# MLA layer with a rank-16 expert FFN on eight cores: projection order within a head, and TensorE transposes of the attention output

### What does this kernel compute?

```python
x = x + attn(layernorm(x))
x = x + ffn(layernorm(x))

def attn(hs):                       # T = 2048, 16 heads
    q = rmsnorm(hs @ q_a_w, q_a_ln_w) @ q_b_w           # 2048 -> 1536 -> 16 x (128 + 64)
    kv_raw = hs @ kv_a_w                                # 512 latent + 16 x 64 rope
    kv = rmsnorm(kv_raw[..., :512], kv_a_ln_w) @ kv_b_w # 16 x (128 k + 128 v)
    k = concat([kv[..., :128], k_rope]); v = kv[..., 128:]
    probs = softmax(causal(q @ k.T * scale))
    return (probs @ v).reshape(T, 16 * 128) @ o_w

def ffn(h):                         # 32 experts, rank 16
    g = normalised softmax(h @ Wr.T) on the top two
    hU = einsum('bth,shr->btsr', h, U)
    out = einsum('bts,btsr,srh->bth', g, hU, V)
    return out * (0.9 + 0.2 * (g @ sigmoid(attr @ Wa[0])))
```

### What does the change do?

The groups of a head run in another order: rope queries right behind the keys, and the `nq` sum behind three value groups in place of one; for the last head, which has no rope group, the first part stays. The pieces end at step 36 of the head before instead of 38. Scores of a head wait for its `qn`, `kn` and `qr` groups instead of `nq`. Three steps after a query block has ended, TensorE transposes its divided output in four 128x128 pieces into the PSUM bank that held it, and VectorE copies that to `A_ATT` (two buffers), from where it is stored, features first; the next block but one waits for this copy before it writes those banks. The output stage loads with a plain DMA. The weights of the last stage (`ow` 12 to 15, `wrt`, `ua`, `va`), which GpSimd's queue loaded all together at the start of the last head, are issued in three parts behind the mask of the last head's first, second and third query blocks.

```diff
--- before.py
+++ after.py
@@ -54,7 +54,8 @@
 L_QACC = 80896
 L_KVACC = 84992
 NP = 6
-NAT = 3
+NAT = 2
+A_ATT = 87168
 P_UA = 41984
 P_VA = 50176
 P_WR = 88576
@@ -100,8 +101,8 @@
         "kr_st0", "kr_st1", "kr_st2", "kr_st3",
         "wq0", "wq1", "wr0", "wr1", "wkv0", "wkv1", "kr_in0", "kr_in1",
         "set_rdy", "pj_pe", "pj_ev", "sq_rdy", "bp_rdy", "bl_act", "bs_act",
-        "bias_rdy", "s_pe", "exp_act", "mask_rdy", "pv_pe", "at_ev", "at_st0",
-        "at_st1", "at_st2", "o_pe", "x2_ev", "at_in0",
+        "bias_rdy", "s_pe", "exp_act", "mask_rdy", "pv_pe", "at_ev", "gt_pe",
+        "gt_ev", "at_st0", "at_st1", "o_pe", "x2_ev", "at_in0",
         "at_in1", "at_in2", "at_in3", "xr_in0", "xr_in1", "xr_in2", "xr_in3",
         "xr_in4", "out_st0", "out_st1", "out_st2", "out_st3", "out_st4",
         "l2_var", "l2_log", "l2_rstd", "h2_rdy", "t2_pe", "t2_ev", "hu_pe",
@@ -204,7 +205,7 @@
     qn = [("qn", h, t) for t in range(4)]
     v = [("v", h, t) for t in range(4)]
     nk, nq = [("nk", h, 0)], [("nq", h, 0)]
-    order = kn + qn[:1] + nk + qn[1:] + qr + v[:1] + nq + v[1:]
+    order = kn + qr + qn[:1] + nk + qn[1:] + v[:3] + nq + v[3:]
     size = {"kn": (4, 216), "qn": (12, 216), "qr": (12, 216), "v": (16, 57), "nk": (8, 110),
             "nq": (8, 110)}
     return [(kind, at, t, *size[kind]) for kind, at, t in order]
@@ -212,12 +213,26 @@
 
 GROUPS = [proj_groups(h) for h in range(NH)]
 G_BASE = [sum(len(g) for g in GROUPS[:h]) for h in range(NH + 1)]
-LAST_FILL = 38
+LAST_FILL = 36
+
+
+def ended(st):
+
+    if not 0 <= st < NS * NH:
+        return None
+    h, n = divmod(st, NS)
+    qg, j, _ = STEPS[n]
+    return 4 * h + qg if j == 4 * qg + 3 else None
 
 
 def place(h, kind):
 
     return G_BASE[h] + max(n for n, g in enumerate(GROUPS[h]) if g[0] == kind)
+
+
+def ready(h):
+
+    return max(place(h, "qn"), place(h, "kn"), place(h, "qr") if h < NH - 1 else 0) + 1
 
 
 def fill_table(h):
@@ -279,7 +294,7 @@
     out = nc.dram_tensor("out", [T, D], F32, kind="ExternalOutput").ap()
 
     kr_spill = nc.dram_tensor("kr_spill", [NH * DR, T], BF16, kind="Internal").ap()
-    attn_spill = nc.dram_tensor("attn_spill", [T, NH * DV], BF16, kind="Internal").ap()
+    attn_spill = nc.dram_tensor("attn_spill", [NTC, 128, NH, 128], BF16, kind="Internal").ap()
 
     ident_np = np.eye(128, dtype=ml_dtypes.bfloat16)
     ident_h = nc.inline_tensor(ident_np, "identc").ap()
@@ -352,11 +367,10 @@
                     sync_load_kr(e, h + 1)
                 for qg in range(4):
                     n = 4 * h + qg
-                    e.wait_ge(S["at_ev"], n + 1)
-                    dst = attn_spill[512 * qg:512 * qg + 512, 128 * h:128 * (h + 1)].rearrange(
-                        "(i p) v -> p i v", p=128)
-                    e.dma_start(dst, B(A_AT + 512 * (n % NAT), 512).rearrange(
-                        "p (i v) -> p i v", v=128)).then_inc(S[f"at_st{n % NAT}"], 16)
+                    e.wait_ge(S["gt_ev"], n + 1)
+                    dst = attn_spill[4 * qg:4 * qg + 4, :, h, :].rearrange("c p t -> p c t")
+                    e.dma_start(dst, B(A_ATT + 512 * (n % NAT), 512).rearrange(
+                        "p (c t) -> p c t", t=128)).then_inc(S[f"at_st{n % NAT}"], 16)
             for b in range(NAT):
                 e.wait_ge(S[f"at_st{b}"], 16 * len(range(b, 4 * NH, NAT)))
             for c in range(NA):
@@ -389,8 +403,8 @@
 
         def sync_load_at(e, c):
 
-            dst = B(P_AT + 2048 * (c % NA), 2048).rearrange("p (f t) -> p f t", t=128)
-            e.dma_start_transpose(dst, attn_spill[128 * c:128 * (c + 1), :]).then_inc(
+            e.dma_start(B(P_AT + 2048 * (c % NA), 2048),
+                        attn_spill[c].rearrange("p h t -> p (h t)")).then_inc(
                 S[f"at_in{c % NA}"], 16)
 
         def sync_load_x(e, c):
@@ -431,18 +445,6 @@
                 if h + 2 < NH:
                     e.wait_ge(S["pj_pe"], G_BASE[h + 1])
                     pool_load_head(e, h + 2)
-                if h == NH - 1:
-                    e.wait_ge(S["pj_pe"], G_BASE[NH])
-                    for k in range(12, 16):
-                        e.dma_start(B(ow_at(k), 2048), ow[128 * k:128 * (k + 1), :]).then_inc(
-                            S["wow"], 16)
-                    e.dma_start(B(P_WR, 512), wrt).then_inc(S["wffn"], 16)
-                    for k in range(2):
-                        e.dma_start(B(P_UA + 4096 * k, 4096),
-                                    ua[:, 4096 * k:4096 * (k + 1)]).then_inc(S["wffn"], 16)
-                    for k in range(2):
-                        e.dma_start(B(P_VA + 4096 * k, 4096),
-                                    va[:, 4096 * k:4096 * (k + 1)]).then_inc(S["wffn"], 16)
                 for n, (qg, j, r) in enumerate(STEPS):
                     if j >= 4 * qg:
                         st = NS * h + n
@@ -450,6 +452,22 @@
                         dg = B(A_P + 512 * (st % NP) + 128 * r, 128)
                         e.tensor_tensor(dg, dg, B(O_KEEP, 128), ALU.mult).then_inc(
                             S["mask_rdy"], 1)
+                    if h == NH - 1 and j == 4 * qg + 3 and qg < 3:
+                        pool_load_last(e, qg)
+
+        def pool_load_last(e, part):
+
+            if part == 0:
+                e.wait_ge(S["pj_pe"], G_BASE[NH])
+                e.dma_start(B(P_WR, 512), wrt).then_inc(S["wffn"], 16)
+                for k in range(12, 16):
+                    e.dma_start(B(ow_at(k), 2048), ow[128 * k:128 * (k + 1), :]).then_inc(
+                        S["wow"], 16)
+                return
+            off, src = (P_UA, ua) if part == 1 else (P_VA, va)
+            for k in range(2):
+                e.dma_start(B(off + 4096 * k, 4096), src[:, 4096 * k:4096 * (k + 1)]).then_inc(
+                    S["wffn"], 16)
 
         def pool_load_block(e, n):
 
@@ -578,12 +596,15 @@
                         pe_scores(e, st + 1)
                     for piece in FILL[h][n]:
                         pe_proj(e, *piece)
+                    if ended(st - 3) is not None:
+                        pe_gen_t(e, ended(st - 3))
                     if st >= 1:
                         pe_pv(e, st - 1)
             pe_pv(e, NS * NH - 1)
+            pe_gen_t(e, 4 * NH - 1)
 
             e.wait_ge(S["wow"], 256)
-            e.wait_ge(S["at_ev"], 4 * NH)
+            e.wait_ge(S["gt_ev"], 4 * NH)
             for i in range(NTC + 3):
                 pe_out_step(e, i)
 
@@ -688,12 +709,20 @@
             if end == size:
                 m.then_inc(S["pj_pe"], 1)
 
+        def pe_gen_t(e, gen):
+
+            e.wait_ge(S["at_ev"], gen + 1)
+            for i in range(4):
+                m = e.transpose(PBH(2 + 2 * (gen % 2), 128 * i, 128),
+                                B(A_AT + 512 * (gen % NAT) + 128 * i, 128), B(O_ID, 128))
+            m.then_inc(S["gt_pe"], 1)
+
         def pe_scores(e, st):
             h, n = divmod(st, NS)
             qg, j, r = STEPS[n]
             b = h % 2
             if n == 0:
-                e.wait_ge(S["pj_ev"], place(h, "nq") + 1)
+                e.wait_ge(S["pj_ev"], ready(h))
             if st >= 2:
                 e.wait_ge(S["exp_act"], st - 1)
             o, w = 128 * r, 512 - 128 * r
@@ -712,7 +741,7 @@
             if n == 0:
                 e.wait_ge(S["pj_ev"], G_BASE[h + 1])
             if j == 0 and gen >= 2:
-                e.wait_ge(S["at_ev"], gen - 1)
+                e.wait_ge(S["gt_ev"], gen - 1)
             masked = j >= 4 * qg
             p = A_P + 512 * (st % NP)
             order = [*range(r + 1, 4), r] if masked else range(4)
@@ -821,7 +850,10 @@
                         dve_bias(e, h + 1)
                     if st >= 1:
                         dve_gen(e, st - 1)
+                    if ended(st - 3) is not None:
+                        dve_gen_t(e, ended(st - 3))
             dve_gen(e, NS * NH - 1)
+            dve_gen_t(e, 4 * NH - 1)
             for i in range(NTC + 3):
                 dve_out_step(e, i)
 
@@ -951,6 +983,14 @@
                                         F(F_RT2, 1, 0, 32), -SCALE)
             m.then_inc(S["bias_rdy"], 1)
 
+        def dve_gen_t(e, gen):
+
+            e.wait_ge(S["gt_pe"], gen + 1)
+            if gen >= NAT:
+                e.wait_ge(S[f"at_st{gen % NAT}"], 16 * (gen // NAT))
+            e.tensor_copy(B(A_ATT + 512 * (gen % NAT), 512),
+                          PBH(2 + 2 * (gen % 2), 0, 512)).then_inc(S["gt_ev"], 1)
+
         def dve_gen(e, st):
 
             h, n = divmod(st, NS)
@@ -961,8 +1001,6 @@
             e.wait_ge(S["pv_pe"], st + 1)
             e.reciprocal(F(F_RZ + 4 * (gen % 2), 4).rearrange("p (b i s) -> p b i s", b=2, s=1),
                          PV(gen)[:, :, :, 128:129])
-            if gen >= NAT:
-                e.wait_ge(S[f"at_st{gen % NAT}"], 16 * (gen // NAT))
             e.drain()
             e.tensor_tensor(
```

### What did one profiled run look like?

How to read it: one execution, slowest core, us unless ns; L and a number is a source line. 1 busy time by engine, 2 the same in 40 slices (tenths; PEclk the granted TensorE clock), 3 DMA queues, 4 the chain that set the end, 5 groups by cost and what they waited for, 6 DMA issues and landing times.

```text
span 1655.8 us, 29031 instructions; the slowest of 8 cores (1638.9 to 1655.8 us)
## 1 busy us (share of the span) xinstructions
PE 1495.3 (90%) x10065; PEld 792.4 (48%) x10065; DVE 658.4 (40%) x1241; ACT 540.0 (33%) x931; POOL 236.8 (14%) x404
## 2 busy tenths in 40 slices
PE   4899999999988989989899898999968999999985
PEld 2444444444555555545555455555533444444442
DVE  6661222223433344333443334443412455445542
ACT  3541111100244444545445454555550110111110
POOL 0222443001110111102211122111120000000000
PEclk9999999999999999999999999999988999999996
DMA  9730222354920221111212012110097133334211
GB/s 240 233 52 11 39 38 37 78 105 77 150 39 11 36 42 33 25 28 36 43 33 40 13 36 43 36 30 13 18 167 196 27 127 111 105 104 128 102 52 76
DMA packets 92921, 116.37 MB, mean 70 GB/s; under 512 B 70640, under 2 KB 74864, under 8 KB 86128
## 3 DMA queue, kind: packets, MB, share of 16 engines
q1 hardware_dynamic: 80448, 75.58, 15.0%
q0 software_dynamic: 12336, 38.94, 14.9%
HBM read 115.70 MB, written 29.36 MB: 88 GB/s over the span
## 4 chain that ended last, share of the span: by engine, by line
PE 72%; DVE 9%; DMA 6%; DVEq 5%; issue 4%; ACT 3%; POOL 0%; SPq 0%; ACTq 0%; POOLq 0%
PE PS L503 20%; PE PS L679 14%; PE PS L603 8%; PE PS L701 5%; PE PS L723 5%; PE PS L703 5%; DMA AB<-kr_spill 3%; PE PS L645 3%; PE PS L614 3%; PE PS L673 3%; DMA attn_spill<-AB 2%; PE PS L668 2%; DVEq L966 2%; DVE AB L929 1%; PE PS L685 1%
## 5 line engine op out<-in xcount | busy, mean ns | idle before, releaser
L1093 ACT ACTIVATE AB<-PS,AF 128x512 bf16<-128x512 f32 (+3 forms) x640 | 394.9, 623 | 347.7 <-PE PS L703 328.8
L503 PE MATMUL PS<-AB 128*128 128x512 bf16 x1536 | 336.8, 382 | 5.2 <-ACT AB L988 5.2
L679 PE MATMUL PS<-AB 128*128 128x512 bf16 x1152 | 315.5, 382 | 4.9 <-DVE AB L913 4.5
L701 PE MATMUL PS<-AB 128*128 128x512 bf16 (+3 forms) x640 | 224.1, 350 | 26.3 <-ACT AB L1093 25.5
L603 PE MATMUL PS<-AB 128*128 128x512 bf16 x1024 | 232.9, 382 | 12.9 <-DMA AB<-attn_spill 12.9
L503 PEld LDWEIGHTS PS<-AB 128*128 128x128 bf16 x1536 | 150.7, 98 | 189.0 <-issue 12.5
L723 PE MATMUL PS<-AB 128*128 128x129 bf16 x2176 | 230.9, 221 | 4.5 <-POOL AB L451 4.3
L723 PEld LDWEIGHTS PS<-AB 128*128 128x128 bf16 x2176 | 168.1, 98 | 133.6 <-issue 23.4
L703 PE MATMUL PS<-AB 128*128 128x512 bf16 (+3 forms) x640 | 223.8, 350 | 0.0
L451 POOL TENSOR_TENSOR AB<-AB 128x128 bf16<-128x128 bf16 x256 | 117.8, 467 | 656.7 <-ACT AB L1093 655.5
L679 PEld LDWEIGHTS PS<-AB 128*128 128x128 bf16 x1152 | 111.7, 98 | 131.4 <-issue 11.4
(11 more groups left out here) (100 smaller groups left out, 1040.5 us busy)
## 6 DMA issues: line engine op xcount, KB each, us to landing
AB<-x SPq DMA_DIRECT2D x17, 1024.0 KB, 6.7
AF<-x SPq DMA_DIRECT2D x15, 1024.0 KB, 7.3
AB<-wab POOLq DMA_DIRECT2D x24, 512.0 KB, 7.0
out<-AB SPq DMA_DIRECT2D x9, 1024.0 KB, 4.3
AB<-ow POOLq DMA_DIRECT2D x16, 512.0 KB, 22.1
attn_spill<-AB SPq DMA_DIRECT2D x64, 128.0 KB, 2.0
out<-AF SPq DMA_DIRECT2D x7, 1024.0 KB, 4.4
AB<-qbn POOLq DMA_DIRECT2D x16, 384.0 KB, 6.9
```

The lines of the kernel that those rows point to most:

```text
L503: m = e.matmul(PB(2 + u % NU), B(weight_at(n) + 128 * k, 128), B(O_LN1 + 2048 * k + 512 * g, 512), start=(k == 0), stop=(k == 15), skip_gr ...
L679: m = e.matmul(PB(bank), B(w + 128 * k, 128), B(O_QLAT + 2048 * k + 512 * part, 512), start=(k == 0), stop=(k == size - 1), skip_group_che ...
L701: e.matmul(PB(st % 2, o, w), B(A_KN + 2048 * b + 128 * j, 128), B(A_QN + 2048 * b + q0, w), start=True, stop=False, skip_group_check=True)
L1093: e.activation(B(A_P + 512 * (st % NP) + o, w), PB(st % 2, o, w), ACT.Exp, bias=F(F_NB + h % 2, 1), scale=SCALE).then_inc(S["exp_act"], 1)
```

### What were the times without the change?

| | us |
|---|---|
| time, median of 3 runs | 1659.09 (1653.71 to 1660.78) |
| the profiled execution's own time | 1658.0 |
| its span, slowest core (core 2) | 1655.8 |
| spans of the eight cores | 1638.9 to 1655.8 |
| TensorE busy (matmul) | 1495.3, 90% of the span |
| VectorE busy | 658.4, 40% |
| ScalarE busy | 540.0, 33% |
| GpSimd busy | 236.8, 14% |
| DMA queue of the sync engine | 80448 packets, 75.58 MB |
| DMA queue of GpSimd | 12336 packets, 38.94 MB |
| attention, by the trace | about 440 to 1240 |

### Faster or slower?

Slower: a run takes 4.7% more time than it did.

| | before | after |
|---|---|---|
| time, median | 1659.93 us | 1737.47 us |
| ratio, 95% interval | | 1.0469 [1.0414, 1.0523] |
| profiled execution, its own time | 1658.0 us | 1746.2 us |
| its span on core 2 | 1655.8 us | 1722.0 us |
| granted clock on core 2, mean | 0.977 | 0.963 |

The change made the kernel slower by 4.7%. The page after is of core 6, where the granted clock was lower than on most cores of that execution; its first lines are these.

The account below looks back on a forecast made before the run. The prediction took TensorE to bound the attention stage, busy about 92 us of each 100. Its terms, -26 for the sums, +14 for the transposes and -4 at attention's end, made -16: 1643 us, between 1625 and 1664.

Parts of the forecast that it names:

- The sums of squares give back 26 us: Attention stage: three quarters of TensorE's 34.4 us wait for VectorE's squares, before the nk and nq sums, would go, -26 us.
- The wait for the exponential: Attention stage: TensorE's wait of the scores for the exponential, 23.4 us, was left as it is.
- The transposes cost TensorE 14 us: Attention stage: 256 new transposes on TensorE, at the rate of 16 in 0.89 us, would add 14 us.
- VectorE has room for the copies: Attention stage: 64 copies of about 0.70 us each go to VectorE, which was said to have room.
- The strongest way to the other side: Rope keys' load, behind a later store, might cost TensorE 3 us in 15 heads: about 1685 us; chance of slower 0.15.
- The end of attention gives 4 us: Stop before the output projection: the plain load and the spread of the weights may save 4 us.

### Why was the prediction wrong?

The prediction was 1643 us, 16 us faster; measured were 1737.47 us, 78 us slower. The step that failed is the price of the transposes: the sum counted their work, 14 us, and no wait. The main cause of the loss is that wait. TensorE executes in order, and the transposes of a head's first query block were put three steps behind its end. The division that they read stands on VectorE behind the squares of the next head's keys, and those wait for the rope keys from DRAM. TensorE stood 62.2 us there in all on one core, up to 6.7 us at a time, nearly once in every head. With the rope keys loaded ahead of the head's last store, and nothing else altered, the changed kernel took 1652.2 us; with the first block's transposes eight steps after its end and the keys as late as ever, 1640.86 us. Against the quickest execution of the changed kernel, 1728.40 us, these are 76 and 88 us less.

Point by point:

- *The sums of squares give back 26 us.* Right in kind, a little low: the new order of the projections, with its earlier end and the scores' new wait and without the transposes, took 1626.06 us against 1657.28 for the kernel before in the same runs, which is 31 us, and the 38.7 us of idle time before the sums went to none. The wait for the exponential stayed, as forecast (23.4 and 23.3 us). What the prediction did not see is that 17.8 of the 34.4 us that it read, those in front of the key sums, came from the late rope keys.
- *The transposes cost TensorE 14 us.* Here the sum failed. Their work was cheaper: with the later transposes, and so without the stops within the heads, the kernel took 14.8 us more than with the new order alone (1640.86 against 1626.06), of which about 7 belong to the end of attention (TensorE's waits there are 7.9 and 12.6 us against 13.3), so some 8 for 256 transposes. What was left out is that a transpose is also a wait of TensorE for VectorE, and that it stands where VectorE is already known to be standing. The late rope keys were in the rows before the change: VectorE waited 40.6 us for them, and TensorE some 18 us behind it at the key sums. The new order put enough other work in between to hide that; the transposes put a new reader right behind the same load.
- *VectorE has room for the copies.* True and beside the point: it was busy 39% of the span after. Its order counts, not its share. The copies were also cheaper than assumed, 0.42 us against 0.70.
- *The strongest way to the other side* named the late load of the rope keys behind the store, 3 us a head and about 1685 us. The suspect was right; how it reaches TensorE, through the division that the transposes read, was missing, and so its price was too low. VectorE was late by about 6 us a head (51.0 us in 14 waits, and 2.4 us of squares behind each); TensorE stood for the part of it that lay beyond its third step, about 4 us a head, and the clock came on top. Nor does 1685 follow from its terms: 45 us for 15 heads and 14 for the transposes on top of 1659 make 1718 us with none of the gain, and 1688 with all of it.
- *The clock* was not in the sum. In the 3 us behind a stop of 6.72 us the granted clock was 0.50, which is the 1.2 GHz level, and a matmul of 512 columns took 0.63 us instead of 0.38; in the next 3 us the clock was 0.97. It was so behind most stops, not all: behind ten of the 15 the four transposes took 0.53 to 0.59 us, otherwise 0.38 to 0.45. On core 2, loading the keys earlier took 49.7 us off the wait (61.6 to 11.9) but 73.0 off the span (1722.0 to 1649.0). Most of the other 23.3 us is put down to the clock: between 490 and 1150 us it was 0.96 after and 1.00 with the earlier load, and 0.04 of these 660 us is 26 us, an estimate. No run changed the clock alone. The Trainium skill, "TensorE: Matmul & The Clock Gate", What's actually happening, says that the default state is throttled and activity releases the throttle; the 0.50 behind the stop agrees.
- *The end of attention gives 4 us.* It cost some 7 instead. The load without transposition was 1.4 us shorter (3.29 against 4.72), though with the old order of the projections it took 4.84. But the store of the last head's second block takes 34.22 us among the weight loads, and the copy of the last block, with two buffers only, waits for it. TensorE's stop went from 12.9 to 19.9 us. Which of the two, fewer buffers or later weights, makes the 7 us was not tried. The rows speak for the buffers: the first block's store, for which the copy would have waited with three, had landed by 1291.00 us, and the copy began at 1309.37.

The sum as it was, on core 2: 62 for the new stops, some 8 for the transposes and 7 at the end of attention, less 38.7 of the sums, makes +38, and the span grew by 66.2, from 1655.8 to 1722.0 us. The parts come from differences between kernels, so they are good to a few microseconds; some 28 are left for the clock and smaller things, which is near the estimate of 26. Why core 6, the slowest of that execution, was longer still (1744.7 us, at a granted clock of 0.945) is not shown.

With the first block's transposes eight steps after its end the kernel was 16 us faster than before (1640.86 against 1657.28), which is the number predicted. That is luck in part: it is made of some -31, +8 and +7 us, where the prediction had -26, +14 and -4.

### What carries over to other kernels?

An engine whose waits are hidden may be made to harm by the next dependency on it: before you put work on the bounding engine that reads another's output, look at what stands ahead of that output in the other engine's own order, and read its waits there, not its busy share. Moving the reader five steps later, or the blocking load one store earlier, was worth 88 and 76 us here. And measure the parts of a change by themselves: the new order alone, at 1626.06 us, was the quickest kernel of all, and the rest of the change cost some 15 us more even without the stops in the heads.

### What did the runs show of the hardware?

- VectorE keeps its program's order through a wait for a transfer: the division, whose input was there, ran only at 610.25 us, behind squares that had waited 6.19 us for DRAM. The Trainium skill, "TensorE: Matmul & The Clock Gate", Architectural detail, calls the queues of ScalarE and VectorE strict FIFO; the trace agrees.
- The price of these stops was more than their length: 49.7 us of stops less made 73.0 us of span less, while the granted clock between 490 and 1150 us went from 0.96 to 1.00.
- A store of 128 KB, 1.9 us at the median after the change, took 31.0 to 36.4 us in the chain at the end of attention of each of the six kernels, while GpSimd's queue carried the weights.
- VectorE copied a bf16 tile of 128x512 out of PSUM in 0.42 us, where an f32 tile of that size took 0.69.
